# Cross attention's scores turned to keys on the partitions, low parts of the weights on GpSimd, row sums on VectorE

**Trace summary.** How to read it: one execution, slowest core, us unless ns; L and a number is a source line. 1 busy time by engine, 2 the same in 40 slices (tenths; PEclk the granted TensorE clock), 3 DMA queues, 4 the chain that set the end, 5 groups by cost and what they waited for, 6 DMA issues and landing times. The chain is left out here.

```text
span 3420.9 us, 64165 instructions
## 1 busy us (share of the span) xinstructions
PE 3244.0 (95%) x20422; PEld 2936.5 (86%) x20422; DVE 1854.9 (54%) x4147; ACT 1819.2 (53%) x4754; POOL 1415.0 (41%) x1387
## 2 busy tenths in 40 slices
PE   7997989999999999999999999999999999998978
PEld 6767978998989999989988898999988999987867
DVE  4541156555655555555566556555565556664334
ACT  2332255566666666666656666565666566664321
POOL 0002254444444444444444444444444444443230
PEclk9998999999999999999999999999999999999989
DMA  1114321111111111111111111111111111102521
GB/s 56 32 30 171 143 82 49 50 49 48 48 48 48 55 50 48 48 48 48 48 49 49 50 56 53 48 48 48 52 53 48 51 48 48 48 24 90 189 92 43
DMA packets 251165, 204.04 MB, mean 60 GB/s; under 512 B 159376, under 2 KB 227456, under 8 KB 250224
## 3 DMA queue, kind: packets, MB, share of 16 engines
q1 hardware_dynamic: 242288, 186.95, 18.7%
q10 hardware_dynamic: 8832, 16.52, 1.2%
HBM read 164.91 MB, written 34.87 MB: 58 GB/s over the span
## 5 line engine op out<-in xcount | busy, mean ns | idle before, releaser
L940 POOL TENSOR_TENSOR split_ctx_lo<-split_ctx_raw,split_ctx_hi 128x384 fp32r<-128x384 f32 x504 | 510.7, 1027 | 900.6 <-ACT split_ctx_hi L986 900.6
L962 ACT ACTIVATE ca_weights<-ca_scores,ca_neg_groupmax 112x384 f32<-112x384 f32 (+1 forms) x1024 | 596.8, 584 | 368.7 <-DVE ca_neg_groupmax L1016 354.7
L1016 DVE TENSOR_REDUCE ca_neg_groupmax<-ca_scores 112x1 f32<-112x384 f32 (+1 forms) x1024 | 559.9, 554 | 201.7 <-PE ca_scores L88 200.3
L1040 DVE TENSOR_TENSOR ca_weightsT_lo<-ca_turned,ca_weightsT_hi 128x448 fp32r<-128x448 f32 (+1 forms) x832 | 510.1, 620 | 198.3 <-ACT ca_weightsT_hi L971 190.5
L86 PE MATMUL ca_scores<-split_w_hi,split_ctx_hi 128*128 128x256 f32 (+1 forms) x1664 | 476.4, 286 | 18.0 <-ACT ca_weights L962 8.2
L971 ACT ACTIVATE ca_weightsT_hi<-ca_turned 128x448 fp32r<-128x448 f32 (+1 forms) x832 | 440.9, 539 | 95.9 <-PE ca_turned L1092 92.2
L925 POOL TENSOR_TENSOR ca_weights<-ca_weights,ca_factor 112x1152 f32<-112x1152 f32 x224 | 472.2, 2108 | 17.5
L1092 PE MATMUL ca_turned<-ca_ident,ca_weights 112*128 112x112 f32 (+1 forms) x3328 | 443.8, 260 | 35.5 <-DVE ca_weightsT_lo L1040 35.5
L88 PE MATMUL ca_scores<-split_w_hi,split_ctx_lo 128*128 128x256 f32 (+1 forms) x1664 | 466.7, 280 | 0.0
L87 PE MATMUL ca_scores<-split_w_lo,split_ctx_hi 128*128 128x256 f32 (+1 forms) x1664 | 466.1, 280 | 0.0
L1092 PEld LDWEIGHTS ca_turned<-ca_ident,ca_weights 112*128 112x128 f32 (+1 forms) x3328 | 373.2, 137 | 98.7 <-DVE ca_weightsT_lo L1040 58.3
(11 more groups left out here) (162 smaller groups left out, 6274.0 us busy)
## 6 DMA issues: line engine op xcount, KB each, us to landing
split_ctx_raw<-ctx SPq DMA_DIRECT2D x96, 768.0 KB, 4.6
split_ctx_raw<-ctx SPq DMA_DIRECT2D x32, 696.0 KB, 4.5
qT<-qp_q_stage ACTq DMA_DIRECT2D x32, 448.0 KB, 2.4
ca_q_raw<-qT SPq DMA_DIRECT2D x32, 448.0 KB, 5.8
oT<-ca_out_stage SPq DMA_DIRECT2D x64, 224.0 KB, 2.8
oe_o_raw<-oT SPq DMA_DIRECT2D x32, 448.0 KB, 3.3
qp_w_raw<-w_q SPq DMA_DIRECT2D x32, 256.0 KB, 2.6
oe_wo_raw<-w_o SPq DMA_DIRECT2D x32, 256.0 KB, 2.7
```

Of the source, the lines that this page charges most:

```text
L940: nc.gpsimd.tensor_tensor(clo[:, r, c, 0:w], craw[:, r, c, 0:w], chi[:, r, c, 0:w].bitcast(F32), ALU.subtract).then_inc(c_lo, 1)
L962: nc.scalar.activation(pr[:, k, g * GROUP:g * GROUP + GW[g]], bank[0:PAIR, BANK_OF[step], 0:GW[g]], ACT.Exp, bias=nmax[:, k, g:g + 1], acc ...
L1016: nc.vector.tensor_reduce(nmax[:, k, g:g + 1], bank[0:PAIR, BANK_OF[step], 0:GW[g]], AX_X, ALU.max, negate=True).then_inc(gmax_ok, 1)
L1040: nc.vector.tensor_tensor(ptl[0:CW[c], c % 4, :], tb[0:CW[c], c % NTB, 0:NQ], pth[0:CW[c], c % 4, :].bitcast(F32), ALU.subtract).then_inc( ...
```

**Old kernel.**

| what | value |
|---|---|
| median of 3 runs | 3425.09 us (3420.57 to 3425.18) |
| span of the profiled execution | 3420.9 us |
| TensorE (PE) busy over the span | 3244.0 us, 95% |
| VectorE (DVE) busy | 1854.9 us, 54% |
| ScalarE (ACT) busy | 1819.2 us, 53% |
| GpSimd (POOL) busy | 1415.0 us, 41% |
| DMA traffic | 204.04 MB, mean 60 GB/s |

**Computes.**

```python
hidden = concatenate([context, latents], axis=1)          # 1556 keys per sequence
q = (latents @ Wq).reshape(b, 56, 4, 8, 128)              # 4 key/value heads, 8 query heads each
k = (hidden @ Wk).reshape(b, 1556, 4, 128)
v = (hidden @ Wv).reshape(b, 1556, 4, 128)
scores = einsum('bqhgd,bkhd->bhgqk', q, k) / sqrt(128)
attn = softmax(scores, axis=-1)
out = einsum('bhgqk,bkhd->bqhgd', attn, v).reshape(b, 56, 4096) @ Wo
```

**Patch.** All four key/value heads of a sequence are now done in one go (16 sequences x 4 periods), so each context is loaded and split once. The scores of a period (8 query heads x 56 = 448 columns) are computed with 128 keys on the partitions, in 13 chunks. ScalarE copies each chunk to SBUF, VectorE keeps a running maximum over the chunks; four transposes, one reduction and four transposes of broadcast rows spread the maximum over all partitions; VectorE subtracts it from all chunks in four parts, and ScalarE takes the exponentials in place. ScalarE makes the weights' high parts, GpSimd their low parts, in a ring of six chunks; VectorE adds up the weights' chunks, and the division by the row sum moves behind the product with V. The 104 transposes of the weights are gone. A period's program for TensorE is: the products of the last period's weights with V, interleaved with this period's scores, and then a batch of projections for later periods (13 of V or, in every other period, 8 of K). The query projection splits the weights of K and V whole and all of the first context.

The core of the diff:

```diff
     def __init__(self, m):
-        self.w_raw = m.sb("w_raw", [P, 2, DC, WC])
-        self.w_hi = m.sb("w_hi", [P, 2, DC, WC], F32R)
-        self.w_lo = m.sb("w_lo", [P, 2, DC, WC], F32R)
+        self.w_hi = m.sb("w_hi", [P, 2, DC, D], F32R)
+        self.w_lo = m.sb("w_lo", [P, 2, DC, D], F32R)
         self.c_raw = m.sb("ctx_raw", [P, 2, DC, GWMAX])
-        self.c_hi = m.sb("ctx_hi", [P, 2, DC, GWMAX], F32R)
-        self.c_lo = m.sb("ctx_lo", [P, 2, DC, GWMAX], F32R)
+        self.c_hi = m.sb("ctx_hi", [P, DC, KEYS], F32R)
+        self.c_lo = m.sb("ctx_lo", [P, DC, KEYS], F32R)
...
-NT = 4 * HPS
-NS2 = NT * NG
+NJ = KVH
+NK, NV = 2 * NG, NCH
+KV_BATCH = 2 * (NK + NV)
+KV_FROM = (0, NK, NK + NV, 2 * NK + NV, KV_BATCH)
+NBANK = 5
+RING = 6
+PART = 4
+PARTS = [range(n, min(n + PART, NCH)) for n in range(0, NCH, PART)]
+NPART = len(PARTS)
+NMAX = NCH - 1
+CX = NG * DC
...
-                    elif step[0] == "S":
-                        n, unit = step[1], (i, step[2])
-                        k, g = SCORE[n]
-                        need(dve, s_ps, unit, NS2, n + 1)
-                        nc.vector.tensor_reduce(nmax[:, k, g:g + 1], bank[0:PAIR, BANK_OF[step], 0:GW[g]], AX_X, ALU.max,
-                                                negate=True).then_inc(gmax_ok, 1)
-                        if g == NG - 1:
...
-                    elif step[0] == "T":
-                        _, j, c = step
-                        if c == 0:
-                            need(pe, p_ok, (i, 0), NT - 1, min(4 * (j + 1), NT - 1))
-                            if j == HPS - 1:
-                                need(pe, p_last, (i, 0), 1, 1)
-                        if c >= NTB:
-                            need(pe, t_lo, (i, 0), 2 * NCH, NCH * j + c - NTB + 1)
-                        for q in range(4):
-                            last = nc.tensor.transpose(tb[0:CW[c], c % NTB, q * PAIR:(q + 1) * PAIR],
-                                                       pr[:, 4 * j + q, c * P:c * P + CW[c]], idn[0:PAIR, 0:PAIR])
-                        last.then_inc(t_ps, 1)
...
+        pr = m.sb("weights", [P, NCH, NQ])
+        pth = m.sb("weights_hi", [P, RING, NQ], F32R)
+        ptl = m.sb("weights_lo", [P, RING, NQ], F32R)
+        mx = m.sb("keymax", [P, NQ])
+        su = m.sb("keysum", [P, NQ])
+        rmax = m.sb("rowmax", [PAIR, 4])
+        rsum = m.sb("rowsum", [PAIR, 4])
+        rinv = m.sb("inv_rowsum", [PAIR, 4])
+        oraw = m.sb("out_raw", [P, NQ])
+        ost = m.sb("out_stage", [P, 2, NQ])
+        bank = m.ps("bank", [P, NBANK, BANK])
+        wide = m.ps("max_wide", [P, BANK])
+        acc = m.ps("out", [P, 2, BANK])
...
+            def low_weights(unit, j, c):
+                w = CW[c]
+                need(pool, hi_ok, unit, CHUNKS, j * NCH + c + 1)
+                nc.gpsimd.tensor_tensor(ptl[0:w, c % RING], pr[0:w, c], pth[0:w, c % RING].bitcast(F32),
+                                        ALU.subtract).then_inc(lo_ok, 1)
+            def run(unit, first, last):
+                for j in range(NJ):
+                    if not (first and j == 0):
+                        for c in range(RING, NCH):
+                            low_weights(unit, j - 1, c)
+                    if j == NJ - 1 and not last:
+                        low_ctx(unit, 2)
+                        low_ctx(unit, 3)
+                    if not (last and j == NJ - 1):
+                        low_queries(unit, j + 1)
+                    for c in range(RING):
+                        low_weights(unit, j, c)
+                        if j == 2 and not last and c in (3, RING - 1):
+                            low_ctx(unit, c // 4)
...
+            def scores_out(unit, j, c):
+                w = CW[c]
+                need(act, s_ps, unit, CHUNKS, j * NCH + c + 1)
+                need(act, lo_ok, unit, CHUNKS, (j - 1) * NCH + c + 1)
+                need(act, sum_ok, unit, NJ * NMAX, (j - 1) * NMAX + max(c, 1))
+                nc.scalar.activation(pr[0:w, c], bank[0:w, c % NBANK, 0:NQ], ACT.Copy).then_inc(s_out, 1)
+            def exponentials(unit, j, part):
+                c0, c1 = PARTS[part][0], PARTS[part][-1] + 1
+                w = CW[c0]
+                need(act, sub_ok, unit, NJ * NPART, j * NPART + part + 1)
+                nc.scalar.activation(pr[0:w, c0:c1], pr[0:w, c0:c1], ACT.Exp).then_inc(exp_ok, 1)
+            def high_weights(unit, j, c):
+                w = CW[c]
+                need(act, exp_ok, unit, NJ * NPART, j * NPART + c // PART + 1)
+                free = j * NCH + c - RING if c >= RING else (j - 1) * NCH + latest(NCH, RING, c)
+                need(act, pv_ok, unit, CHUNKS, free + 1)
+                nc.scalar.activation(pth[0:w, c % RING], pr[0:w, c], ACT.Copy).then_inc(hi_ok, 1)
...
+            def period(unit, j, before, after, first, last):
+                for c in range(NCH):
+                    if before and c + RING < NCH:
+                        high_weights(unit, j - 1, c + RING)
+                    scores_out(unit, j, c)
+                at = (4, 6, 8, 8) if j % 2 == 0 else (2, 3, 4, 4)
+                if j == NJ - 1 and not last:
+                    high_ctx(unit, 2)
+                for n in range(NK if j % 2 else NV):
+                    if after:
+                        high_kv(unit, j, n)
+                    if n == 0 and before:
+                        out_raw(unit, j)
+                    if n == 1 and j == NJ - 1 and not last:
+                        high_ctx(unit, 3)
+                    for part in range(NPART):
+                        if n == at[part]:
+                            exponentials(unit, j, part)
+                            if part < 2:
+                                high_weights(unit, j, 2 * part)
+                                high_weights(unit, j, 2 * part + 1)
+                            if part == NPART - 1:
+                                for c in range(4, RING):
+                                    high_weights(unit, j, c)
+                    if n == at[-1] + 1 and after:
+                        high_queries(unit, j + 1)
+                    if j == 2 and not last and n in (9, 11):
+                        high_ctx(unit, (n - 9) // 2)
...
+            def key_max(unit, j, c):
+                w = CW[c]
+                need(dve, s_out, unit, CHUNKS, j * NCH + c + 1)
+                if c > 1:
+                    need(dve, max_ok, unit, NJ * NMAX, j * NMAX + c - 1)
+                nc.vector.tensor_tensor(mx[0:w], bank[0:w, c % NBANK, 0:NQ], pr[0:w, 0] if c == 1 else mx[0:w],
+                                        ALU.max).then_inc(max_ok, 1)
+            def row_max(unit, j):
+                need(dve, mt_ps, unit, NJ, j + 1)
+                nc.vector.tensor_reduce(rmax[:], turned(wide), AX_X, ALU.max).then_inc(rmax_ok, 1)
+            def shift(unit, j, part):
+                c0, c1 = PARTS[part][0], PARTS[part][-1] + 1
+                w = CW[c0]
+                need(dve, mb_ps, unit, NJ, j + 1)
+                nc.vector.tensor_tensor(pr[0:w, c0:c1], pr[0:w, c0:c1],
+                                        wide[0:w, 0:NQ].unsqueeze(1).broadcast_to([w, c1 - c0, NQ]),
+                                        ALU.subtract).then_inc(sub_ok, 1)
...
+            def sums(unit, j, part):
+                for c in PARTS[part]:
+                    w = CW[c]
+                    need(dve, exp_ok, unit, NJ * NPART, j * NPART + part + 1)
+                    if c == 1:
+                        need(dve, st_ps, unit, NJ, j)
+                        nc.vector.tensor_tensor(su[:], pr[:, 0], pr[:, 1], ALU.add).then_inc(sum_ok, 1)
+                    elif c > 1:
+                        need(dve, sum_ok, unit, NJ * NMAX, j * NMAX + c - 1)
+                        nc.vector.tensor_tensor(su[0:w], su[0:w], pr[0:w, c], ALU.add).then_inc(sum_ok, 1)
...
+            def divide(unit, j):
+                need(dve, sb_ps, unit, NJ, j)
+                need(dve, acc_out, unit, NJ, j)
+                need(dve, o_out[(j - 1) % 2], unit, 16 * NJ // 2, 16 * ((j - 1) // 2))
+                nc.vector.tensor_tensor(ost[:, (j - 1) % 2], acc[:, j % 2, 0:NQ], oraw[:], ALU.mult).then_inc(o_ok, 1)
...
+            def period(unit, j, before, after):
+                for c in range(NCH):
+                    if c >= 1:
+                        key_max(unit, j, c)
+                def kv(upto):
+                    if after:
+                        for n in range(*upto):
+                            low_kv(unit, j, n)
+                kv((0, 1))
+                row_max(unit, j)
+                shift(unit, j, 0)
+                if before:
+                    row_sum(unit, j)
+                kv((1, 3))
+                shift(unit, j, 1)
+                kv((3, 5) if j % 2 == 0 else (3, 4))
+                shift(unit, j, 2)
+                shift(unit, j, 3)
+                kv((5, 6) if j % 2 == 0 else (4, 5))
+                if before:
+                    divide(unit, j)
```

(145 more changed lines are left out.)

416 lines of the change are left out of this document (145 added, 271 removed).

**Outcome.** New time over old: 1.0317, so slower.

The changed kernel takes 3533.07 us (3530.68 to 3533.53, 4 runs) against 3424.5 us: 1.0317 times the time before, 95% interval 1.0302 to 1.0331. The span of the profiled execution is 3528.9 us (before 3420.9).

A forecast was written before the change was run, and what follows sets the result against it. TensorE was taken to bound the stage: two periods of about 78 us replace an 82.1 us pass, 32 x 4 us gives 130 us, less about 10 at the ends, so 3300 us, range 3190 to 3410.

The forecast's parts named there:

- TensorE's work falls to about 71 us in two periods: Cross attention: without 104 transposes, with some 32 small ones (3.2 us), TensorE's work falls to about 71 us, against 82.1 per pass.
- TensorE's only new wait is for the banks that VectorE frees: Next scores wait for banks VectorE frees near its period's end: about 4 us with V, 1 to 3 with K.
- An addition with both operands in SBUF takes 0.8 us: VectorE's twelve row-sum additions per period: 7.4 us at 620 ns each, 12.7 at 2.37 ns per element; 0.8 us each used.
- TensorE's clock: TensorE in the stage: full granted clock before the change; the prediction named no change of it and no cost.
- where the stage begins and ends: Ends of cross attention: the first scores and the last softmax stand more alone and cost about 10 us.
- The strongest way to a slower kernel: GpSimd's low parts and VectorE's additions slow each other: 7 us wait per period, two periods 85 us, 3520 us; slower 0.18.

**Why the prediction was wrong.**

The forecast was 3300 us, faster than before, in a range of 3190 to 3410; measured were 3533 us, 3.2% slower. It put two of the new periods, which do the work of one pass of before, at 78 us: 71 of work and 7 of waits. They take 86.6 us: 71.8 of work at full clock, 9.1 of idle time and 5.7 more in which TensorE is busy. The main cause is that VectorE's row-sum additions, with both operands in SBUF, and GpSimd's subtractions for the weights' low parts hold each other up: with the running sum in PSUM instead, the kernel took 3358.75 us, 174 us less.

- **TensorE's work falls to about 71 us in two periods, since 104 transposes go and some 32 small ones come: right.** Before, TensorE was busy for 773.3 of 800 us, at 83.6 us per pass 81 us. In the kernel with the shortest waits (the next queries' high part made early on ScalarE, eleven of the twelve additions cut to 8 columns) it was busy for 767.28 of 800 us at full clock, at 74.8 us per two periods 72 us. That is 9 us less. The pass to hold this against had been put at 82.1 us, from a count of context splits, and takes 83.6.
- **TensorE's only new wait is for the banks that VectorE frees, 4 us in a period with V and 1 to 3 with K: the step that failed.** The estimate gave GpSimd no place in the period's order, only a speed. After the change TensorE waited 71.1 us in 18.5 periods, 3.8 us each, for GpSimd's low parts of the weights. In GpSimd's program the low part of the next queries stood in front of the weights, and there GpSimd waited more than 20 us per period for a high part that ScalarE made last. With that high part made early this wait fell to 2.4 us in 800, and the wait for VectorE's banks appeared in its place, 71.7 us or 3.7 us per period: the predicted wait was real, but hidden. The Trainium skill, page "TensorE: Matmul & The Clock Gate", section "Architectural detail: the array is 16× 32×32, not 1× 128×128", calls GpSimd's queue strictly first in, first out; the trace agrees, with six high parts ready up to 8.8 us before the low part of the first of them began.
- **An addition with both operands in SBUF takes 0.8 us: mis-sized.** It took 1.01 us on average, 0.61 where GpSimd stood still and 1.37 where GpSimd ran without a pause; GpSimd's subtractions took 1.34 us on average, 1.15 where no addition ran and 1.50 beside one. This is the main cause of the slowdown: with the running row sum kept in PSUM, so that ten of the twelve additions read only one operand from SBUF, and the work and the order of the queues as they were, those additions took 0.63 us and the kernel 3358.75 us, 174 us less than the change and 67 us less than the kernel before beside it (3425.56). The Trainium skill, page "SBUF — State Buffer", section "Who interferes with whom", says that a VectorE instruction with two SBUF inputs contends with a GpSimd instruction that reads SBUF, and that one with at most one such input, outside the two-port modes, does not. Both halves hold here, at 1.01 and 0.63 us.
- **TensorE's clock: put at nothing, and the largest part of the miss.** The granted clock was 0.95 in the stage, after 1.00 before. In one period it was 0.55, the lower level of 1.2 GHz with a little of the upper, for 3.3 us after TensorE had been busy for 2.7 of 5.8 us. Per two periods of 86.6 us TensorE was idle for 10.5%, 9.1 us, where the forecast had 7, and busy for 77.5 us where the work at full clock takes 71.8. Of these 5.7 us the granted clock accounts for some 4.3 (an estimate: 5% of 86.6 us); the rest was not taken apart. With the running row sum in PSUM the granted clock was 0.99, and more than half of the 2.7 us gained per period was busy time (37.2 us instead of 38.7).
- **The balance.** Per two periods against one pass: 9 us less work, 6.3 us more idle time (9.1 against 2.8), 5.7 us more in which TensorE is busy, together 3.0 us more than the 83.6 of before, 96 of the 109 us of the stage. The other 13 lie where the stage begins and ends, for which the forecast had set 10.
- **The strongest way to a slower kernel was named as the mutual slowing of GpSimd's low parts and VectorE's additions, each period with 7 us of waits, two periods at 85 us and 3520 us: the main cause, and the time near by luck.** Measured were 86.6 us and 3533 us, but TensorE was idle for 4.6 us per period, not 7, and part of that came from GpSimd's order; the rest is busy time, most of it the clock's. It was given a chance of 0.18. The trace of the kernel before had shown a VectorE subtraction with both operands in SBUF at 2.37 ns per element beside GpSimd, and the change puts twelve such additions into each period beside thirteen GpSimd subtractions; beside a GpSimd without pauses they took 1.37 us for 448 columns, 3.1 ns per element.
- **Both causes together.** Making the high part of the next queries early gave 89 us alone, the row sum in PSUM 174 alone, both 303 (3229.91 us, with nothing left out, 0.9435 times the kernel before). So the turned scores themselves were sound; what cost the time was the place of one operand and the place of one instruction on the side engines.

**What to carry to other kernels.**

Where work moves to VectorE and GpSimd at once, count an instruction with both operands in SBUF at its price beside the other engine (here 1.01 us on average and up to 1.4, instead of 0.61), and look for an operand that can lie in PSUM. Write down for each in-order engine what stands in front of the instruction that the critical engine waits for, and when that one's input is made. When a fix gains little, look at what TensorE waits for now: a second wait of the same length may have been hidden behind the first. Where new waits come in, look at TensorE's granted clock too: part of what they cost can stand in its busy time.

**What was not expected of the hardware.**

An addition of 8 columns instead of 448 still took 580 ns on average beside GpSimd, between 155 and 1115 ns: it waits up to about as long as a GpSimd instruction lasts (1154 ns), whatever its own size. The Trainium skill, page "SBUF — State Buffer", section "Summary: rules for kernel authors", has the second of the two fully blocked until the first finishes; the 1115 ns agree. Where additions of 448 columns and low parts both ran without a pause they went in step, one of each every 1.47 us. That is less than the 0.61 and 1.15 us that they take alone come to, so part of each still overlaps the other.

TensorE's granted clock came down with waits of a few us: in the period shown, waits of 2.25 and 0.54 us were followed by 0.55 for 3.3 us. The size of the wait alone does not tell it: with the row sum in PSUM TensorE waited 3.1 us per period for the same instruction, instead of 3.8, and the granted clock was 0.99 instead of 0.95.
